# Selective scan on one core: rows of C and B brought two per step over eleven steps, and GpSimd's inflow product one step ahead in the first tile

**Profiler page.** How to read it: one execution, slowest core, us unless ns; L and a number is a source line. 1 busy time by engine, 2 the same in 40 slices (tenths; PEclk the granted TensorE clock), 3 DMA queues, 4 the chain that set the end, 5 groups by cost and what they waited for, 6 DMA issues and landing times. The chain is left out here.

```text
span 1653.2 us, 23851 instructions
## 1 busy us (share of the span) xinstructions
PE 1396.5 (84%) x8087; PEld 946.5 (57%) x8087; DVE 820.4 (50%) x2032; ACT 594.2 (36%) x1359; POOL 562.9 (34%) x677
## 2 busy tenths in 40 slices
PE   7998998777777774788858998999999987779998
PEld 4766675433333453777736767755666554446555
DVE  2223215679788848434434337930341349974222
ACT  2444246754546310133321113452234123333233
POOL 1000001279797900465648325500001037750000
PEclk9999999989999985799965597999979997988999
DMA  7111108000000020599932200020000200000000
GB/s 270 50 40 42 51 1 343 1 1 0 1 0 1 0 79 28 159 288 290 286 112 55 60 1 1 2 102 0 1 26 1 102 1 2 2 2 1 0 1 27
DMA packets 57655, 100.53 MB, mean 61 GB/s; under 512 B 13251, under 2 KB 35892, under 8 KB 55132
## 3 DMA queue, kind: packets, MB, share of 16 engines
q1 hardware_dynamic: 37212, 79.71, 14.1%
q0 software_dynamic: 9408, 9.65, 2.4%
q10 hardware_dynamic: 10944, 9.97, 1.7%
HBM read 78.81 MB, written 26.38 MB: 64 GB/s over the span
## 5 line engine op out<-in xcount | busy, mean ns | idle before, releaser
L187 PE MATMUL ps<-pick,ident_bf 128*128 128x512 bf16 x348 | 114.7, 401 | 48.8 <-POOL big L2173 20.7
L1159 POOL TENSOR_TENSOR s<-s,wa 128x690 f32<-128x690 f32 (+1 forms) x64 | 106.3, 1676 | 17.3 <-DVE s L1195 17.3
L1063 PE MATMUL ps<-s,ident 128*128 128x345 f32 (+1 forms) x256 | 97.3, 504 | 16.7 <-POOL s L1159 16.4
L1587 PE MATMUL ps<-big 128*128 128x128 f32 x616 | 87.1, 285 | 23.9 <-DMA big<-in_experts 16.5
L1587 PEld LDWEIGHTS ps<-big 128*128 128x128 f32 x616 | 76.3, 195 | 34.6 <-issue 22.4
L905 POOL TENSOR_TENSOR xn<-s 128x1104 f32<-128x1104 f32 x2 | 5.0, 2520 | 261.8 <-SPq L93 261.8
L1558 POOL DMA_INDIRECT big<-x_rows,block_idx x80 | 82.0, 1026 | 33.8 <-POOL idle L1557 24.4
L292 PE MATMUL ps<-big,wa 128*128 128x256 f32 (+1 forms) x352 | 86.0, 405 | 0.6 <-ACT s L233 0.6
L187 PEld LDWEIGHTS ps<-pick,ident_bf 128*128 128x128 bf16 x348 | 32.6, 102 | 83.7 <-issue 23.2
L411 ACT ACT_TABLE_LOAD x15 | 19.2, 1283 | 169.0 <-PEq L93 169.0
L1103 ACT ACTIVATE s<-big,small 128x340 f32<-128x340 f32 (+1 forms) x120 | 64.7, 590 | 37.4 <-DVE s L1195 24.0
(11 more groups left out here) (350 smaller groups left out, 3305.6 us busy)
## 6 DMA issues: line engine op xcount, KB each, us to landing
big<-in_experts SPq DMA_DIRECT2D x80, 256.0 KB
y_rows<-zeros SPq DMA_DIRECT2D x1, 13824.0 KB, 38.0
big<-in_experts SPq DMA_DIRECT2D x80, 128.0 KB
y_rows<-big ACTq DMA_DIRECT2D x76, 128.0 KB
wa<-in_w SPq DMA_DIRECT2D x8, 1024.0 KB, 5.0
wb<-in_pick SPq DMA_DIRECT2D x1, 2048.0 KB, 13.2
wa<-in_fc_q SPq DMA_DIRECT2D x2, 1024.0 KB, 5.9
wb<-in_mw SPq DMA_DIRECT2D x1, 2048.0 KB, 9.2
```

Of the source, the lines that this page charges most:

```text
L187: nc.tensor.matmul(m.bank(bank), m.ident_bf[:, :], m.pick[:, 0:BANK], start=True, stop=True)
L1063: ins = nc.tensor.matmul(m.bank(Y, width[g]), m.ident[:, :], seen[s % 3][:, e * width[g]:(e + 1) * width[g]], start=False, stop=i == PAIRS ...
L1159: nc.gpsimd.tensor_tensor(both(seen[s % 3], width[g]), both(state[s % 3], width[g]), c_rows[:, 2 * i:2 * i + 2, 0:width[g]], ALU.mult).the ...
L1587: ins = nc.tensor.matmul(m.ps[:, to:to + P], w[r][:, half * D + k * P:half * D + (k + 1) * P], xt[r][:, k * P:(k + 1) * P], start=k == 0, ...
```

**Old kernel.**

| what | value |
|---|---|
| time, median of 3 runs | 1646.51 us (1646.33 to 1663.31) |
| the profiled execution's own time; its span | 1655.3 us; 1653.2 us |
| busy: PE, DVE, ACT, POOL | 1396.5, 820.4, 594.2, 562.9 us |
| selective scan's 96 steps, from their first to their last instruction | about 322 to 578 us |
| L1195, VectorE's scans | 96, of 1.56 to 1.88 us |
| scans start at (first tile, steps 0, 1, 2, 5, 7; step 8) | 326.84, 329.83, 335.61, 348.32, 356.67; 359.37 us |
| L1120, ScalarE's copies of rows | 66, of 0.45 to 0.51 us |
| stretch 372 to 394 us (22 us): DVE, POOL, ACT busy | 21.97, 22.00, 10.43 us |
| stretch 436 to 456 us (20 us): DVE, POOL, ACT busy | 20.00, 18.54, 10.68 us |

**Computes.**

```python
def _ssm(x, x_proj_w, dt_w, dt_b, A_log, D_skip):
    xp = jnp.einsum('bli,pi->blp', x, x_proj_w)
    delta = jax.nn.softplus(xp[..., :1] * dt_w[:, 0] + dt_b)
    Bp = xp[..., 1:DS + 1]
    Cp = xp[..., DS + 1:]
    A = -jnp.exp(A_log)
    dA = jnp.exp(delta[..., None] * A)
    dB = delta[..., None] * Bp[:, :, None, :] * x[..., None]

    def step(h, inp):
        dA_t, dB_t, C_t = inp
        h = dA_t * h + dB_t
        return (h, jnp.einsum('bdn,bn->bd', h, C_t))
    h0 = jnp.zeros((x.shape[0], DI, DS), x.dtype)
    _, ys = lax.scan(step, h0, (jnp.swapaxes(dA, 0, 1), jnp.swapaxes(dB, 0, 1), jnp.swapaxes(Cp, 0, 1)))
    y = jnp.swapaxes(ys, 0, 1)
    return y + x * D_skip
```

**Change tried.** Rows that were brought pair by pair of states (two or four in a step) over nine steps or so are given a step each by a table: in the first group from before step 0 to step 7, later two at a step over eleven steps, from step 2 of the last tile of the group before. TensorE spreads half of a step's rows before it adds the product and half between the two additions; before, they came ahead of the additions in the first group and behind them at a change. ScalarE makes the four skip matrices in step 1 rather than ahead of step 0. GpSimd makes its inflow product one step ahead in the first tile and two ahead after it, as before.

```diff
@@ -1009,9 +1009,19 @@
     both = lambda a, w: a[:, 0:2 * w].rearrange("p (n w) -> p n w", n=2)
     Y, ROW, RING = 6, 7, 3
     pooled = [s for s, (_, _, i) in enumerate(steps) if i in POOLED]
-    rows = [(g, i, b, e) for g in range(len(GROUPS)) for i in range(PAIRS)
-            for b in ((False, True) if i in POOLED else (False,)) for e in range(2)]
+
+
+    FIRST_ROWS = ((-1, 0, False), (0, 1, False), (1, 2, True), (2, 2, False), (3, 3, False), (3, 5, True),
+                  (4, 4, False), (5, 5, False), (6, 6, False), (6, 7, True), (7, 7, False))
+    NEXT_ROWS = ((0, False), (1, False), (2, False), (2, True), (3, False), (4, False), (5, False), (5, True),
+                 (6, False), (7, True), (7, False))
+    brought = {(0, i, b): at for at, i, b in FIRST_ROWS}
+    for g in range(1, len(GROUPS)):
+        for n, (i, b) in enumerate(NEXT_ROWS):
+            brought[g, i, b] = (g * TILES - 1) * PAIRS + 2 + n
+    rows = [(g, i, b, e) for g, i, b in brought for e in range(2)]
     row_count = lambda g, i, b: rows.index((g, i, b, 1)) + 1
+    rows_at = lambda s: [r for r, (g, i, b, _) in enumerate(rows) if brought[g, i, b] == s]
 
     def at_psum(s, w):
 
@@ -1039,17 +1049,15 @@
                                                m.parts[:, 0, at[g] + o:at[g] + o + n], start=True, stop=True)
                 ins.then_inc(b_ready, 1)
 
-            def spread_rows(g, i):
-                for r, (rg, ri, b, e) in enumerate(rows):
-                    if (rg, ri) != (g, i):
-                        continue
-                    if r:
-                        pe.wait_ge(row_taken, r)
-                    row = (0 if b else DS) + 2 * i + e
-                    nc.tensor.matmul(m.bank(ROW, width[g]), m.pick[:, row * P:(row + 1) * P],
-                                     m.parts[:, 0, at[g]:at[g] + width[g]], start=True, stop=True).then_inc(row_ready, 1)
-
-            def add_y(s):
+            def spread_row(r):
+                g, i, b, e = rows[r]
+                if r:
+                    pe.wait_ge(row_taken, r)
+                row = (0 if b else DS) + 2 * i + e
+                nc.tensor.matmul(m.bank(ROW, width[g]), m.pick[:, row * P:(row + 1) * P],
+                                 m.parts[:, 0, at[g]:at[g] + width[g]], start=True, stop=True).then_inc(row_ready, 1)
+
+            def add_y(s, between=()):
                 g, k, i = steps[s]
                 if i == 0:
                     if s:
@@ -1063,23 +1071,27 @@
                     ins = nc.tensor.matmul(m.bank(Y, width[g]), m.ident[:, :],
                                            seen[s % 3][:, e * width[g]:(e + 1) * width[g]], start=False,
                                            stop=i == PAIRS - 1 and e == 1, skip_group_check=True)
+                    if e == 0:
+                        for r in between:
+                            spread_row(r)
                 ins.then_inc(summed, 1)
 
             spread_b(0)
-            spread_rows(0, 0)
             spread_b(1)
-            spread_rows(0, 1)
-            for s, (g, k, i) in enumerate(steps):
+            for r in rows_at(-1):
+                spread_row(r)
+            for s in range(len(steps)):
                 if s + 2 < len(steps):
                     spread_b(s + 2)
-                if k == 0 and g == 0 and i + 2 < PAIRS:
-                    spread_rows(0, i + 2)
-                if s >= 2:
-                    add_y(s - 2)
-                if k == TILES - 1 and g + 1 < len(GROUPS) and i:
-                    spread_rows(g + 1, i - 1)
-                if k == 0 and g and i == 0:
-                    spread_rows(g, PAIRS - 1)
+                now = rows_at(s)
+                if s < 2:
+                    for r in now:
+                        spread_row(r)
+                    continue
+                half = len(now) // 2
+                for r in now[:half]:
+                    spread_row(r)
+                add_y(s - 2, now[half:])
             add_y(len(steps) - 2)
             add_y(len(steps) - 1)
 
@@ -1105,10 +1117,9 @@
                         tokens(delta[:, k, at[g]:at[g] + width[g]])[:, :, 1:], ACT.Exp, scale=m.small[:, c:c + 1])
                 ins.then_inc(decay_ready, 1)
 
-            def take_rows(g, i):
-                for r, (rg, ri, b, e) in enumerate(rows):
-                    if (rg, ri) != (g, i):
-                        continue
+            def take_rows(s):
+                for r in rows_at(s):
+                    g, i, b, e = rows[r]
                     act.wait_ge(row_ready, r + 1)
                     if g:
                         last = steps.index((g - 1, TILES - 1, i))
@@ -1121,19 +1132,15 @@
 
             act.wait_ge(cleared, 1)
             rates(0)
-            take_rows(0, 0)
-            for k in range(TILES):
-                nc.scalar.activation(skip[k], m.ident[:, :], ACT.Copy, scale=m.v("D_skip", k)).then_inc(skip_ready, 1)
-            take_rows(0, 1)
-            for s, (g, k, i) in enumerate(steps):
+            take_rows(-1)
+            for s in range(len(steps)):
                 if s + 1 < len(steps):
                     rates(s + 1)
-                if k == 0 and g == 0 and i + 2 < PAIRS:
-                    take_rows(0, i + 2)
-                if k == TILES - 1 and g + 1 < len(GROUPS) and i:
-                    take_rows(g + 1, i - 1)
-                if k == 0 and g and i == 0:
-                    take_rows(g, PAIRS - 1)
+                if s == 1:
+                    for k in range(TILES):
+                        nc.scalar.activation(skip[k], m.ident[:, :], ACT.Copy,
+                                             scale=m.v("D_skip", k)).then_inc(skip_ready, 1)
+                take_rows(s)
 
         @block.gpsimd
         def _(pool):
@@ -1150,8 +1157,9 @@
 
             pool.wait_ge(m.y_cleared, 16)
             for s, (g, k, i) in enumerate(steps):
-                if s + 2 in pooled:
-                    make_flow(s + 2)
+                ahead = 1 if s + 1 < PAIRS else 2
+                if s + ahead in pooled:
+                    make_flow(s + ahead)
                 pool.wait_ge(scanned, s + 1)
                 pool.wait_ge(row_taken, row_count(g, i, False))
                 if s >= 3:
```

**Effect.** The kernel now needs 1.5% less time.

| | before | after |
|---|---|---|
| time, median | 1649.42 us (1646.33 to 1663.31, 4 runs) | 1626.35 us (1621.38 to 1632.41, 4 runs) |
| ratio | | 0.9845, 95% interval 0.9807 to 0.9883 |
| profiled execution's own time; span | 1655.3; 1653.2 us | 1624.21; 1622.4 us |
| stage, VectorE's first instruction to its last gate | 322.35 to 577.55: 255.2 us | 325.66 to 556.25: 230.6 us |

One more run of before joined the three, hence its new median. The kernel is 1.2 to 1.9% faster.

The account below looks back on a forecast made before the run. It took VectorE and GpSimd as the scan's shared limit, with the first tile bound by ScalarE. Gains of 18 us at the changes and 4 in the first tile sum to 22, taken as 21: 1625.5 us, between 1615 and 1638.

Parts of the forecast that it names:

- The limit: Selective scan, even tiles: VectorE and GpSimd share the limit, busy 21.97 and 22.00 of 22 us between 372 and 394 us.
- three places: Where rows are brought in the scan (first 28 us, 394 to 436, 476 to 516): 12.2, 12.9, 11.5 us of idle VectorE.
- The sum at the changes: Two changes of columns in the scan: some 3 us stay lost at each, hence 9.9 + 8.5 = 18 us gained.
- The step with four rows: ScalarE at a change of columns: 4.2 us, said to disappear; two rows cost about 2.5, VectorE's pace 2.5 or about 2.2.
- the first wait: At a change of columns ScalarE first waited 6.15 us for GpSimd; this wait was to move a step later.
- The way to the other side: At both changes, rows between TensorE's additions make it wait; eleven steps lose 1 us each: 1664 us; slower by over 1%: 0.03.
- The first tile: Start of the scan: stays bound by ScalarE, but its order improves, for a gain of 4 us.
- three reasons: First tile: GpSimd's first product early, TensorE's slow additions no longer holding ScalarE for 2.9 us, first scan about 1.5 us sooner.

**Why the prediction was right, and where only by its sum.**

The main cause of the measured time: at the two changes of columns, ScalarE no longer makes VectorE wait for rates. It brings 22 rows there in program order with the rates, and it now does so in eleven steps of two, begun a step later, with the rows ahead of and between TensorE's additions. VectorE's waits for rates between 394 and 436 us fell from 6.7 to 0.2 us, and those for TensorE's rows of B from 4.7 to 0.2. In the trace with the old order there and the clock at 1.00 in that stretch they were 4.1 and 4.5 us, so that the larger part of the fall is the order's. With the new order at the changes alone, the first tile left as it was, the kernel took 1622.14 us, a ratio of 0.9845 (0.9823 to 0.9868), and the stage was 19.8 us shorter. A part of it, 4.7 us between the two traces, is TensorE's clock and not the order.

**The limit.** The prediction read VectorE and GpSimd, both busy for 22 of 22 us in an even tile, as the pace, and the 36.6 us in which VectorE was idle in three places as all there was to win. That held: the even tiles kept their 19.3 to 20.4 us with wide columns and 16.2 with narrow ones, and what was won in those places reached the stage's end. The stage went from 255.2 to 230.6 us. One figure was read too high: the narrow tiles' pace is 16.2 us for eight steps, 2.0 a step, not about 2.2. The Trainium skill says in "Trainium Architecture — The Big Picture", Inside one NeuronCore, that each engine has its own instruction stream and that they synchronize only through semaphores. The trace agrees: with the rows begun one step earlier, ScalarE's wait of 6.16 us for GpSimd reached VectorE through TensorE's program, as a wait of 4.43 us.

**The sum at the changes.** It forecast 9.9 + 8.5 = 18 us, with some 3 us left idle at each. Between the two traces the three tiles around each change gave 10.4 + 10.7, with 3.1 and 1.4 us left idle. But this is not all the order's doing. With the first tile changed and the changes left in the old order, the tiles with the changes took 28.6 and 27.2 us in place of 31.6 and 28.9. At the first change TensorE's granted clock stayed at 1.00 there, where before it had fallen to 0.66 in two stretches of 5 us; at the second it fell once instead of twice (0.94 over that tile against 0.88). The falls that were missing were worth 3.0 + 1.7 us. Against this run the new order gives 7.4 at the first change, at the full clock on both sides, and 9.1 at the second, where the one fall left is, by estimate from two waits (2.63 and 1.57 us), worth about 1. So the order's own share is at most 16.4 us, and about 15 by estimate, under the 18 of the forecast: the unforeseen clock filled the gap, and that is luck. The prediction had no term for the clock, although the window from 416 to 436 us gave it as 0.86. The Trainium skill's "TensorE: Matmul & The Clock Gate", Part 1, says that a clock gate passes 1.2 or 2.4 GHz to TensorE by how busy it has been lately. The trace agrees in the two levels, with 3.03 us for a step's additions at the low one and 1.59 at the high one. What set the falls off is open: before each of the two at the first change TensorE did three row matmuls of 0.32 us with 0.54 us of waiting ahead of each, and the same pattern was followed by no fall in the other trace. With two rows a step TensorE idles less there (16.94 us busy of 20 against 14.76), and its clock was 1.00 at both changes after. Whether the new order keeps it up as a rule is not shown by so few traces.

**The step with four rows.** The prediction gave it 4.2 us of ScalarE, against 2.5 with two rows and a pace of 2.2 to 2.5, and named it and the first wait as what the change removes. Both were right, and their sizes are now known. With four-row steps in the new place and at the new start, the three tiles around each change took 3.5 and 5.2 us longer, at the same clock of 1.00; one such step took 4.0 us. With two rows a step but begun one step earlier, they took 3.7 and 4.0 us longer, a lower clock (0.94 and 0.97) included. With the rows between the additions these two nearly add up: undoing both cost 7.8 and 8.3 us, against 7.2 and 9.2 for the sum of the two. The place in TensorE's program is what does not stand alone: behind the new steps it gives 2.8 + 3.2 us, with the old steps -0.4 and 0.8. The new steps with the rows left behind the additions give 4.6 + 5.8 us.

**The way to the other side.** It said that rows between the additions would make them wait for ScalarE, which waits for GpSimd. The mechanism is real and cost 4.4 us in the tile ahead of the first change, and 2.7 ahead of the second, as soon as the rows began a step earlier. At the price of 1 us in each of eleven steps it never showed: it struck at the first row of a change. The later start avoids it. What is left after is a wait of 3.55 us on ScalarE, behind which VectorE waits for rates nowhere longer than 0.25 us at that change.

**The first tile.** Forecast 4 us, measured 4.4; all six traces with the new first tile show 37.0 to 37.1 us up to its gate, the two with the old one 41.5 and 41.7. Two of its three reasons hold: the first scan started 2.4 us after the stage's first VectorE instruction instead of 4.5, and the scan of step 2, which needs GpSimd's first product, 12.1 instead of 13.3. "TensorE's slow additions no longer hold ScalarE for 2.9 us" was wrong: they hold it still, 2.27 us, now ahead of the second row of a pair. The rest lies in the last rows. The last row of B, which GpSimd needs for step 7, was copied 31.1 us after the stage's first instruction before and 27.9 us after, since it now comes ahead of the last row pair of C; the scan of step 7 began at 34.3 and 29.9. Before, VectorE's two longest waits in that tile were for TensorE's rows of B (L1178 multiplies them by x), which stood behind rows for ScalarE:

```profile
347.39 1.03 DVE L1178 TENSOR_TENSOR ps<-big,ps 128x828 f32<-128x828 f32 x1 [5.43 <-PE ps L1038]
...
355.73 1.03 DVE L1178 TENSOR_TENSOR ps<-big,ps 128x828 f32<-128x828 f32 x1 [3.75 <-PE ps L1038]
```

After, the two longest are for GpSimd's inflow products:

```profile
337.74 1.88 DVE L1203 TENSOR_TENSOR_SCAN wb<-ps,small 128x828 f32<-128x828 f32 x1 [4.49 <-POOL small L1154]
...
355.59 1.88 DVE L1203 TENSOR_TENSOR_SCAN s<-ps,small 128x828 f32<-128x828 f32 x1 [4.69 <-POOL small L1154]
```

Which of the first tile's parts does it, the order of the rows, the skip matrices' place or the product one step ahead, was not tried; that the rows' order is the main one is argued from these starts. The clock has a share here too that nothing separates: it was 0.86 up to the first gate in all six traces with the new first tile and 0.75 in the two with the old one.

**The time.** 1625.5 us was forecast and 1626.35 measured, closer than the method deserves. The forecast took 21 us off a median of 1646.51; with its fourth run the median before is 1649.42, and the whole gain 23.1. The stage gave 24.6 us where 21 to 22 were forecast: 4.4 in the first tile, 0.1 in the second, 16.4 at the changes against the run with the old order there, 4.7 by the clock, less 1.0 in the last tile, where two steps' additions ran at the low clock (4.28 us against 2.91). The spans of the two traces differ by 30.8 us; the other 6.2 fell outside the stage, on unchanged instructions.

**What to carry to other kernels.**

Where an engine does periodic extra work in program order with work that a tight loop needs, compare one step's total with the loop's pace, not the average: 22 rows in eight steps and in eleven cost ScalarE the same, but a step of 4.0 us against a pace of 2.5 starves the scan and one of 2.4 hardly does. Ask for a buffer that is to be overwritten only when its last reader is about done, and see what stands behind that request in every engine's program: one step too early cost about 4 us through three engines, a low clock included. Time such a change by marks inside its stage, and read TensorE's clock beside them: the whole program's time hid the 4.4 us of the first tile, which the mark at its end showed in every trace, and the clock moved the same instructions by 3 us.

**What the runs showed of the hardware.**

- The same order of instructions at the same place took 31.6 us in one execution and 28.6 in another, with TensorE's granted clock at 0.66 in two stretches of 5 us in the first and 1.00 throughout in the second. TensorE was busy for 22.2 of the 31.6 us and is not the stage's limit; its slow additions reached VectorE through rows that came late.
- One row through the single bank cost 0.86 us at the full clock (0.45 of copy, 0.41 until the next row had landed) for 345 columns, and in the first tile 0.94 us for 414 columns, or 1.12 while the clock was low (0.50 of copy and 0.44 or 0.62 of waiting). The copy took the same at both clocks; the waiting did not.
- From the last gate to the end, identical instructions took 1061.2 to 1075.7 us in eight traced executions. That is more than half of what the change brought.
